# A graph layer with experts: nodes finished and sent through their experts in units of four tiles during the first gathers, and eight instead of four of 32 record columns picked by TensorE

### Which function is being tuned?

```python
# layer 1, xn = layernorm(x)
h   = relu(xn @ Wp.T + bp)                         # 128 features
agg = segment_sum(edge_weight[:, None] * (h**2)[src], dst)
x   = x + h @ W1.T + b1 + sqrt(agg) @ W2.T + b2
# layer 2, on layernorm(x): attention of 4 heads x 4 experts gives the scores
h     = xn2 @ W_gat
e     = leaky_relu(a_src[src] + a_dst[dst], 0.2)   # edges plus one loop per node
alpha = softmax of e over the edges of each dst
s     = layernorm(segment_sum(h[src] * alpha, dst) + b_gat).mean over heads
gate  = softmax over the two best of the 4 experts
x     = x + sum_e gate[e] * (gelu(xn2 @ mW1[e] + mb1[e]) @ mW2[e] + mb2[e])
```

### What does the change do?

Nodes are finished in 13 units of four tiles (the last has one). Unit u starts at a fixed gather group, `FIRST[u]`; a group's window is kept from reaching back into nodes already finished, and the slow path for windows that don't fit runs ahead of the gathers instead of behind them. A unit's steps, and the up and down matmuls of its four experts, are put one by one into the slots of the gather groups. x and h are loaded again for each unit from memory, the transposed h from a new table. The expert weights have their own buffer and are loaded in the first stage. Eight of 32 columns of each chunk are picked by TensorE, in two quads of four, with one set of one-hots; GpSimd gathers 24. The picks start when all expert outputs are out. Index copies ahead of the gathers fall away, and loops are unrolled. The final combination loads the nodes in groups beside the expert outputs, in place of one load of all of them.

```diff
-RQ = 4
+UT = 4
+UN = UT * P
+NU = NT // UT
+UNITS = NU + 1
+FIN_STEP = 8.5
+FIN_FIRST = 9.2
+RQ = 8
+RG = 4
 PC = CH - RQ
+FIRST = [-int(-(FIN_STEP * u + FIN_FIRST) // 1) for u in range(NU)] + [GG]
...
+            def gather_group(g):
+                s = g % 2
+                if g >= 2:
+                    pool.wait_ge(mm_done, g - 1)
+                    pool.wait_ge(gate_g, g - 1)
+                apart(pool, 4 * s).then_inc(gate_g, 1)
+                for j in range(ET):
+                    pool.indirect_dma_start(out=g_ring[:, s, j, :], out_offset=None, in_=hp_tab,
+                                            in_offset=bass.IndirectOffsetOnAxis(ap=srcT[:, g, j:j + 1], axis=0)
+                                            ).then_inc(gath[s], 16)
...
+            def up(u, e):
+                n = (tiles_of(u).stop - tiles_of(u).start) * P
+                m = u * NE + e
...
+                for f in range(FB):
+                    after(pe, gelu_done, m * FB + f - 1)
                     for k in range(KD):
+                        mm = nc.tensor.matmul(ps[:, 3 + f % 2, 0:n], w1m[:, e, k, f * P:(f + 1) * P],
+                                              xn2T[:, u % 2, k, 0:n], start=(k == 0), stop=(k == KD - 1))
+                    mm.then_inc(up_mm, 1)
...
+            for g in range(LAST_SLOT):
+                for kind, u, a in PE_SLOTS[g]:
+                    if kind == "out":
+                        outputs(u, a)
+                    elif kind == "turn":
+                        turn(u, a)
+                    elif kind == "feat":
+                        features(u)
+                if g < GG:
+                    if g >= 1:
+                        pe.wait_ge(add_done, g)
+                    aggregate(g, g % 2, g // 2)
+                for kind, a, b in STEPS[g + 1] if g + 1 < len(STEPS) else []:
...
+                for kind, u, a in FFN_SLOTS[g]:
+                    if kind == "up":
+                        up(u, a)
+                    else:
+                        down(u, a)
...
+            quads = [(c, r) for c in range(RC) for r in range(RQ // RG)]
+            pe.wait_ge(y_ev, 2 * NU * NE + NE)
+            spread_rows(quads[0])
+            for n in range(len(quads)):
+                pick_rows(n)
+                if n + 1 < len(quads):
+                    spread_rows(quads[n + 1])
...
+            for g in range(LAST_SLOT):
+                if g < GG:
+                    one_hots(g, g % 2)
+                for kind, u, a in DVE_SLOTS[g]:
+                    unit(kind, u, a)
+                for kind, a, b in STEPS[g] if g < len(STEPS) else []:
+                    do(kind, a, b)
+                if 1 <= g <= GG:
+                    add_window(g - 1, (g - 1) % 2)
...
+            def picks_of(c):
+                if c >= RC:
+                    return
+                for r in range(RQ // RG):
+                    n = c * (RQ // RG) + r
+                    keep_rows_of(n, c, r, c % 2)
+                    if n + 1 < n_quads:
+                        row_one_hots(n + 1)
+            picks_of(0)
+            got = [0, 0]
+            for c in range(NCH):
+                got[c % 2] += 16 * (PC if c < RC else CH)
+                scan_if(c, c % 2, c // 2, got[c % 2])
+                picks_of(c + 1)
...
+def plan_ffn():
+    slots = [[] for _ in range(GG + TAIL_SLOTS)]
+    at = 0
+    for u in range(UNITS):
+        at = max(at, FIRST[u] + 6)
+        for e in range(NE):
+            for kind in ("up", "down"):
+                slots[at].append((kind, u, e))
+                if u < NU:
+                    at += 1
```

More of the change, by code:

```diff
@@ L140, in gnn_ffn @@
+        b12 = carve(big_t, 12 * FC, D)
+        b2_row = carve(big_t, 11 * FC, D)
+        xu = [carve(big_t, (8 + i) * FC, UT * D).rearrange("p (t d) -> p t d", d=D) for i in range(2)]
+        xnu = [carve(big_t, 10 * FC if u < NU else 5 * FC, UT * D).rearrange("p (t d) -> p t d", d=D) for u in range(UNITS)]
+        hu = [carve(big_t, 11 * FC + i * UN, UN) for i in range(2)]
         s_dst = carve(big_t, 4 * FC, FC)
         was_equal = carve(big_t, 5 * FC, FC)
-        w1m = carve(big_x, 0, 4096).rearrange("p (e k f) -> p e k f", e=NE, k=KD)
@@ L317, in gnn_ffn @@
         fy_in = [sem(f"fy_in{i}") for i in range(YS)]
-        fx_in, fo_rdy, fo_out = sem("fx_in"), sem("fo_rdy"), sem("fo_out")
+        fo_rdy, fo_out = sem("fo_rdy"), [sem(f"fo_out{i}") for i in range(YS)]
         scrap = sb("scrap", [P, 5])
@@ L369, in _ @@
                          no_edge[:, :].unsqueeze(1).broadcast_to([P, NT, CR])).then_inc(zero_out, 16)
-            sp.wait_ge(cols_ev, 3)
[L371 to L377, removed]
+            for g in range(NG):
+                sp.wait_ge(h_ev, g + 1)
+                sp.dma_start(h_tab[:, g * GN:(g + 1) * GN], h_now[g % 2]).then_inc(h_out[g % 2], 16)
+                sp.wait_ge(hb_ev, g + 1)
+                sp.dma_start(hp_tab[g * GN:(g + 1) * GN, :].rearrange("(t p) f -> p t f", p=P),
+                             hp_sb[:, :, :]).then_inc(hp_out, 16)
@@ new lines, in load_unit, with store_x2 @@
+            def load_unit(u):
+                tiles = tiles_of(u)
+                n = tiles.stop - tiles.start
+                rows = slice(tiles.start * P, tiles.stop * P)
+                sp.dma_start(xu[u % 2][:, 0:n, :], x[rows, :].rearrange("(t p) d -> p t d", p=P)).then_inc(xh_in[u % 2], 16)
+                sp.dma_start(hu[u % 2][:, 0:n * P], h_tab[:, rows]).then_inc(xh_in[u % 2], 16)
+            def store_x2(u):
+                tiles = tiles_of(u)
+                sp.wait_ge(x2_rdy, u + 1)
+                sp.dma_start(x2_tab[tiles.start * P:tiles.stop * P, :].rearrange("(t p) d -> p t d", p=P),
+                             xu[u % 2][:, 0:tiles.stop - tiles.start, :]).then_inc(x2_out[u % 2], 16)
@@ new lines, in store_tables @@
+            def store_tables(u):
+                tiles = tiles_of(u)
+                rows = slice(tiles.start * P, tiles.stop * P)
+                sp.wait_ge(tab_rdy, u + 1)
+                sp.dma_start(src_tab[rows, :].rearrange("(t p) c -> p t c", p=P), tab[:, tiles, :]).then_inc(tab_out, 16)
+                sp.dma_start(adst_tab[rows, :].rearrange("(t p) c -> p t c", p=P), adst[:, tiles, :]).then_inc(tab_out, 16)
+            sp.wait_ge(ln_xn, NG)
+            sp.dma_start(w1m, mW1.rearrange("e (k p) f -> p e k f", p=P)).then_inc(mw_in, 16)
@@ new lines, in _ @@
+            sp.dma_start(w2m, mW2.rearrange("e (f p) d -> p e f d", p=P)).then_inc(mw_in, 16)
+            for s in range(2):
+                sp.wait_ge(h_out[s], 16 * ((NG + 1 - s) // 2))
+            sp.wait_ge(hb_mm, NG)
+            sp.wait_ge(cols_ev, 3)
+            sp.dma_start(b12, b1.partition_broadcast(P)).then_inc(bias_in, 16)
+            sp.dma_start(b2_row, b2.partition_broadcast(P)).then_inc(bias_in, 16)
+            sp.wait_ge(b2_rdy, 1)
+            load_unit(0)
+            load_unit(1)
@@ L554, in gather_if @@
                     gather_chunk(c, s, n)
-            with pool.Fori(1, RC // 2) as i:
-                for s in range(2):
-                    gather_if(2 * i + s, s, PC)
-            gather_if(RC - 1, 0, PC)
-            gather_if(RC, 1, CH)
-            with pool.Fori(RC // 2 + 1, NCH // 2) as i:
-                for s in range(2):
-                    gather_if(2 * i + s, s, CH)
+            for c in range(2, NCH):
+                gather_if(c, c % 2, PC if c < RC else CH)
             pool.wait_ge(rec_st[0], 16 * (NCH // 2 + 1))
@@ L622, in _ @@
             nc.scalar.activation(sd_x[:, rest], mv_x[:, rest, 1], ACT.Sqrt, bias=eps[:, :]).then_inc(ln_sd, 1)
-            with act.Fori(2, NG - 1) as g:
+            for g in range(2, NG - 1):
                 relu(g)
@@ new lines, in deviation, with normalize @@
+            def deviation(u):
+                act.wait_ge(nd_mv, u + 1)
+                nc.scalar.activation(sd[:, here(u)], mv[:, here(u), 1], ACT.Sqrt, bias=eps[:, :]).then_inc(nd_sd, 1)
+            def normalize(u):
+                act.wait_ge(nd_rs, u + 1)
+                after(act, t2_done, 2 * u if u < NU else 0)
+                at = here(u).start
+                for t in range(tiles_of(u).stop - tiles_of(u).start):
+                    op = nc.scalar.activation(xnu[u][:, t, :], xu[u % 2][:, t, :],
+                                              ACT.Identity, bias=nm[:, at + t:at + t + 1], scale=rs[:, at + t:at + t + 1])
+                op.then_inc(nd_xn, 1)
@@ new lines, in keep_y @@
+            def keep_y(u, e):
+                tiles = tiles_of(u)
+                k = u * NE + e
+                after(act, y_st[k % 2], 16 * (k // 2))
+                if u < NU:
+                    for h in range(2):
+                        act.wait_ge(dn_mm, UT * k + 2 * h + 2)
+                        nc.scalar.activation(y_sb[:, k % 2, 2 * h:2 * h + 2, :],
+                                             ps[:, 5 + h, :].rearrange("p (q d) -> p q d", q=2), ACT.Copy).then_inc(y_ev, 1)
```

(275 more changed lines are left out.)

792 lines of the change are left out of this document (309 added, 483 removed).

### Where does the old version spend its time?

The page is one execution under the profiler, slowest core; times in us unless marked ns, Lnnn a source line. Parts: engine busy times, 40 slices in busy tenths (PEclk is TensorE's granted clock), DMA queues, the critical chain, the costliest instruction groups (busy, mean ns, idle before and its releaser), DMA issues.

```text
span 2445.0 us, 27536 instructions
## 1 busy us (share of the span) xinstructions
PE 1456.7 (60%) x8341; PEld 1081.8 (44%) x8341; DVE 1351.5 (55%) x3500; ACT 342.7 (14%) x503; POOL 1689.5 (69%) x1863
## 2 busy tenths in 40 slices
PE   4533433433345544333377699999999999996000
PEld 2322333333345444333355366666666666665000
DVE  8477566566888987522235524434433443343498
ACT  2200000000000000000034123232322333232000
POOL 1478777777777777777725777777777777777520
PEclk8756565565666666666589899999999999998555
DMA  8231111111222221122113322122222212222856
GB/s 222 60 91 44 47 48 45 48 49 44 59 54 54 62 51 48 44 52 51 49 41 85 111 52 57 23 50 57 57 57 50 57 24 49 57 57 58 247 210 216
DMA packets 141541, 173.39 MB, mean 71 GB/s; under 512 B 59551, under 2 KB 110441, under 8 KB 141348
## 3 DMA queue, kind: packets, MB, share of 16 engines
q0 software_dynamic: 52224, 63.96, 13.4%
q1 hardware_dynamic: 76327, 76.53, 10.1%
q10 hardware_dynamic: 12924, 32.09, 3.5%
HBM read 113.67 MB, written 59.31 MB: 71 GB/s over the span
## 4 chain that ended last, share of the span: by engine, by line
PE 50%; issue 21%; DVE 14%; POOL 10%; DMA 2%; DVEq 1%; SPq 1%; ACT 1%; POOLq 0%; ACTq 0%
PE ps L970 14%; PE ps L958 13%; PE ps L818 9%; POOL ring L483 7%; PE ps L947 4%; DVE big_x L1693 2%; POOL big_h L539 2%; DVE ring L1129 2%; DVE big_t L1202 2%; PE ps L972 2%; DVE big_t L1203 2%; PE ps L834 1%; PE ps L884 1%; PE ps L785 1%; PE ps L885 1%
## 5 line engine op out<-in xcount | busy, mean ns | idle before, releaser
L483 POOL DMA_INDIRECT ring<-hp_tab,g_idx x832 | 842.9, 1013 | 246.9 <-issue 233.2
L539 POOL DMA_INDIRECT big_h<-src_tab,f_idx x700 | 670.7, 958 | 218.6 <-issue 211.5
L818 PE MATMUL ps<-ring 128*128 128x128 f32 x1664 | 383.9, 424 | 704.0 <-issue 506.5
L818 PEld LDWEIGHTS ps<-ring 128*128 128x128 f32 x1664 | 358.6, 327 | 725.3 <-issue 684.9
L970 PE MATMUL ps<-big_x 128*128 128x256 f32 x1568 | 386.9, 390 | 0.6 <-ACT ring L714 0.6
L958 PE MATMUL ps<-big_t,big_x 128*128 (+2 forms) x832 | 351.9, 576 | 0.0
L970 PEld LDWEIGHTS ps<-big_x 128*128 128x128 f32 x1568 | 283.8, 190 | 59.4 <-issue 11.7
L1518 DVE TENSOR_TENSOR big_h<-big_h 128x640 f32<-128x640 f32 x25 | 20.7, 830 | 457.4 <-ACT big_h L670 457.4
L1129 DVE TENSOR_SCALAR ring<-iota_row,g_cols 128x128 f32<-128x128 f32 x832 | 227.0, 363 | 7.2 <-PE ps L785 3.4
L958 PEld LDWEIGHTS ps<-big_t,big_x 128*128 128x128 f32 x832 | 150.2, 191 | 168.3 <-issue 160.0
L1137 DVE TENSOR_TENSOR big_h<-big_h,ps 128x128 f32 x104 | 30.1, 289 | 285.8 <-PE ps L818 258.2
(11 more groups left out here) (326 smaller groups left out, 1457.6 us busy)
## 6 DMA issues: line engine op xcount, KB each, us to landing
y_tab<-ring ACTq DMA_DIRECT2D x12, 2048.0 KB
big_t<-y_tab SPq DMA_DIRECT2D x9, 2048.0 KB, 11.1
ring<-hp_tab,g_idx POOLq DMA_INDIRECT x832
big_h<-src_tab,f_idx POOLq DMA_INDIRECT x700
rec_tab<-big_h SPq DMA_DIRECT2D x25, 384.0 KB
big_x<-x SPq DMA_DIRECT2D x7, 896.0 KB, 12.0
x_tab<-big_x SPq DMA_DIRECT2D x7, 896.0 KB, 4.8
big_x<-x_tab SPq DMA_DIRECT2D x1, 6272.0 KB, 21.7
```

What stands on the lines that cost most here:

```text
L483: pool.indirect_dma_start(out=g_ring[:, s, j, :], out_offset=None, in_=hp_tab, in_offset=bass.IndirectOffsetOnAxis(ap=g_idx[:, h, s * ET + ...
L539: pool.indirect_dma_start(out=rec_in[:, s, j, :], out_offset=None, in_=src_tab, in_offset=bass.IndirectOffsetOnAxis(ap=f_idx[:, s, j:j + 1 ...
L818: mm = nc.tensor.matmul(ps[:, s, 0:P], g_ring[:, s, j, :], oh_ring[:, s, j, :], start=(j == 0), stop=(j == ET - 1))
```

### How fast was the old version?

| what | before |
|---|---|
| median of three runs | 2452.69 us (2449.32 to 2452.74) |
| the profiled execution | 2446.78 us, span 2445.0 us |
| TensorE matmul busy | 1456.7 us (60%) |
| VectorE busy | 1351.5 us (55%) |
| ScalarE busy | 342.7 us (14%) |
| GpSimd busy | 1689.5 us (69%) |
| granted TensorE clock, mean | 0.767 |

### What was predicted before the run?

It took TensorE to bound the first gathers and VectorE's loop, about even with GpSimd's gathers, the record chunks. 2453 - 98 - 35 + 100, rounded with about 5 us for the start, gave 2424 us, range 2345 to 2500.

### Faster or slower?

The edit saved 4.0% of the run time.

The kernel took 2355.17 us (median; 2353.47 to 2356.14) against 2452.64 us before: a ratio of 0.9602, with a 95% interval of 0.9587 to 0.9617. That is 97 us less, where 29 us were forecast.

A forecast was written before the change was run, and what follows sets the result against it.

The forecast's parts named there:

- two nearly equal limits: Expert stage before: TensorE is full, and GpSimd's 28 gathers need about the 35.4 us a chunk takes; both must fall.
- 98 us off: Record stage: a chunk goes from 35.4 us to 31.5 us, 25 times, saving 98 us.
- VectorE's loop of scans and picks: Record chunk: 14.6 us busy, 4.70 one-hots, about 2.5 keeping, 4.4 (twice at half clock) pick matmuls; 27 to 32 us.
- the price of the first stage: First gathers: moved experts lengthen a group from about 10.5 us to 11.5 us with waits, 100 us more.
- The mechanism of that price: First gathers: with the experts, TensorE needs about 11 us a group where the gathers need 10.5.
- the start of the record gathers: Between the stages: node finishing, once alone there, overlaps too, so the records' gathers start some 35 us earlier.
- The other way to a slower kernel: First gathers: in-order waits, clock under 1, 12.5 us a group, 88 us more, 2512 us; any slower result 0.28.

### Why the prediction had the direction right and the size wrong

**The main cause.** The change gains 97 us because it lowers two limits of the record stage together: GpSimd's gathers (28 to 24 a chunk) and TensorE's load (the experts leave). Each alone does little. With the experts moved and the gathers left at 28 the kernel took 2466.77 us, 17 us more than before; with 24 gathers, the experts left in place and no picks for the four columns left out, it took 2424.40 us, 26 us less. The two single steps add up to 9 us less, the two together to 97. The time from chunk to chunk says the same: 35.9 us before, 35.7 with the experts moved alone, 35.4 with the gathers cut alone, 30.4 with both. Over the whole kernel the record stage gave 91 us and the earlier finishing of nodes 57, and the first gathers took back 51. What finishing the nodes early is worth without moving the experts was not run.

The prediction said that two nearly equal limits both have to fall, and that held. Its size for this stage, 98 us off against 91 measured (903 to 812 us), came near partly by luck. It took 3.9 us off each of 25 chunks (35.4 to 31.5). Measured, the chunks from the third on gained 129 us, about 5.6 us each, and the first two lost 38 us, because GpSimd then stood still for 54.4 us, a wait that the prediction did not have. It took 31.5 us from VectorE's loop of scans and picks, put at 27 to 32 us, though the terms named for it add up to 26.2 to 30.6. GpSimd was the limit: 24 gathers at about 1.25 us make the 30.4 us, and VectorE was close behind (it waited for gathers 22 us in all).

**The step that failed: the price of the first stage.** The prediction put 100 us there, as 104 groups of eight gathers that go from 10.5 us each, GpSimd's need, to 11.5, TensorE's need with waits. The second number was right: after, the first group's aggregation starts at 109.7 us and the last group's at 1286.8, 103 steps of 11.43 us. The first was not: before, they start at 107.1 and 1234.2 us, steps of 10.94 us. The last groups' lines, of the kernel before and after (start, length):

```profile
1234.21 3.79 PE ps L818 x16
...
1286.82 2.72 PE ps L826 x16
```

So the price, from the first gather to the last aggregation, was 51 us (1142.2 to 1192.8). The 10.5 us were eight gathers with the gaps ahead of them and nothing else. The groups of GpSimd in that stage before show what was left out, 46 us of busy time and gaps in pacing operations and index copies, 0.45 us a group:

```profile
L483 POOL DMA_INDIRECT ring<-hp_tab,g_idx x832 | 842.9, 1013 | 246.9 <-issue 233.2 <-PE ps L818 4.9
L325 POOL TENSOR_TENSOR scrap<-ones 128x1 f32<-128x1 f32 x103 | 27.1, 264 | 5.0
L478 POOL COPY g_idx<-g_cols 128x16 int32 (+1 forms) x51 | 14.2, 279 | 0.2
```

The stage had also been taken to last from 145 to 1238 us, where the trace has the first gather at 95.4 us and the first aggregation at 107.1; 1093 us over 104 groups gives 10.5 again, so the second error agreed with the first.

**The mechanism of that price was right.** TensorE became the limit of a group. With the experts beside the first gathers cut to about half, and all else left, the stage went back from 1193 to 1141 us and the kernel took 2298.12 us; GpSimd's waits for aggregations there fell from 65.5 to 14.1 us. The price does not lie evenly on the groups: the 65.5 us are 26 waits of up to 10.9 us.

**The second mis-sized term: the start of the record gathers.** The prediction moved it forward by 35 us, which its sum counts from the last aggregation; it moved by 57 (124.8 to 68.0 us). Before, all 49 tiles were finished in that stretch; after, only the last units are, though their steps stand between TensorE's expert matmuls. With these two terms at their measured size the prediction's own sum is 2453 - 98 - 57 + 51 + 5 = 2354 us, near the measured 2355; that the 98 still fits there is the luck told above.

**The other way to a slower kernel did not come.** The prediction's strongest rival had groups stretched to 12.5 us by waits in order and a clock under 1, and 2512 us in all. The mean was 11.43 us; the granted clock was 0.97 between 520 and 890 us, and TensorE was busy 348 of 370 us. Its largest waits there stand ahead of the output matmuls of the units, 8.7 us in all.

**What the change leaves.** GpSimd stands still once for 54.4 us after two chunks of records, since the picks are queued behind the last experts (these end at about 1431 us, the first pick starts at 1437.7) and the third chunk's gathers need the first chunk's scan. Whether picks ahead of the last experts would close that gap was not tried.

### What carries over to other kernels?

When two engines need nearly the same time for a unit of work, price each alone and both together: here the single steps gave +17 and -26 us, and the pair -97. Take the period of a loop from the starts of one instruction in it (first of the last round less first of the first, over the steps), and only then split it into operations: a sum of the costliest operation alone leaves out the small ones between, and the difference of two periods suffers the whole error. When work moves beside another engine's stage, compare what the filled engine then needs for a round with the stage's measured period: here 11.43 against 10.94 us made a price of 51 us.

### What did the runs show of the hardware?

A gather of 128 rows cost GpSimd the same at both row lengths here: the median was 945 ns for rows of 512 bytes and 944 ns for rows of 96 bytes in the kernel before, and 947 ns for both after, with about 0.3 us ahead of the next. Some take longer, up to 2.9 us, so that the means before are 1013 and 958 ns. What the change lowered was the count of gathers, and not their bytes. The Trainium skill, "DMA: Bandwidth & Descriptors", section "Latency and other measured facts", gives about 1 us to the first byte for DMAs issued by GpSimd and puts it down to "the Q7 emission overhead". No run here shows the first byte; the traces show the engine's own busy time, which is of that size.

Taking the experts away made the picks slower. With the experts around them, at a granted clock of 1.00, 84 pick matmuls took 4.13 us, 49 ns each; alone, with TensorE waiting for one-hots between two picks and a granted clock of 0.73 to 0.74, they took 6.0 to 6.8 us (first line before, the others after). The clock has two levels, 2.4 and 1.2 GHz, and such a stretch mixes them.

```profile
1667.30 4.13 PE ps L947 x84
...
1809.02 6.79 PE L978 MATMUL ps<-big_t 128*128 128x112 bf16 x84 [6.61 <-DVE big_t L1477]
...
1824.24 6.05 PE L978 MATMUL ps<-big_t 128*128 128x112 bf16 x84 [7.98 <-DVE big_t L1477]
```

The Trainium skill, "TensorE: Matmul & The Clock Gate", section "Wait — 56ns, not 53.3ns?", has matmuls of N columns start N / 2.4 GHz + 2.5 ns apart at the high level, an estimate of 49.2 ns for 112 columns; the 49 ns agree. The loss did not set the time of a chunk, since its gathers take about 30 us; how much VectorE's loop would gain without it was not measured.
